# Attention outputs by query rows, with the softmax denominator as a 129th column of the product with the values, then transposed

## The chip, the cores and the metric

One Trainium2 chip; the program runs on 8 cores. The metric is the device time in microseconds of the slowest core.

## The reference

```python
xn = _layernorm(x)                                  # x: (4, 2048, 4096) f32
qkv = xn @ w_attn + b_attn                          # 32 heads of 128
scores = einsum('bqhd,bkhd->bhqk', q, k) / 128
scores = where(rel <= 0, scores + slopes * rel, -inf)
attn = softmax(scores)
out = einsum('bhqk,bkhd->bqhd', attn, v).reshape(B, S, 4096) @ w_proj + b_proj
dots = softmax(xn @ centroids.T / 0.1)              # 64 clusters
hits = dots > 0.01                                  # rows and clusters that are switched on
ffn = where(any(hits,1)[:,None] & any(hits,0)[assignments][None,:], xn @ weight.T + bias, 0)
return x + out + ffn
```

## The kernel before

Two cores share one of the four sequences. Even cores (role 0) own the first 10 tiles of 128 rows, odd cores (role 1) the last 6; an odd core also computes keys and values for all 16 tiles. Everything is kept with features on partitions and rows on the free axis. After layernorm and transposes, a loop over the 32 heads projects values, keys and queries (jobs of up to 4 row tiles, each 32 matmuls in four quarters); after each quarter ("slot" s) TensorE gets a little of the attention of the head before: one score tile (`qk`), one product with the values (`av`), a transpose of values, or a part of the cluster scores. ScalarE makes the exponentials. VectorE masks the diagonal blocks, sums the exponentials over keys in f32 (`take`), splits the sums in two bf16 halves (`split`), which TensorE adds over partitions with a matrix of ones (`den`), and takes the reciprocal of the whole 128 x 384 result (`normalise`). After the heads come the feed-forward and output projections, without attention beside them except for the last head. The engines run in order, so a late VectorE operation holds up whatever of TensorE waits for a later one.

Of the kernel before, what the change touches and what calls it, by code (L numbers as in the profile page):

```python
# [27 lines left out]
NBC = 34  # L28

# [14 lines left out]
class Role:  # L44
# [4 lines left out]
    own: list  # L49
    nct: int  # L50
# [7 lines left out]
    def __post_init__(self):  # L58
        self.nv, self.nq = len(self.groups), len(self.own)
        self.own0 = self.own[0][0]  # L60
        self.ow = 128 * sum(n for _, n in self.own)
        self.nj = 2 * self.nv + self.nq
        self.ns = 4 * self.nj
        self.jobs = NH * self.nj
        self.nob = len(self.scored) // 4

        self.steps = [(c, j) for c, (t, n) in enumerate(self.own) for j in range(t + n)]
        self.nst = len(self.steps)
        self.ends = [sum(1 for s in self.steps if s[0] <= c) for c in range(self.nq)]
        self.diag = [j >= self.own[c][0] for c, j in self.steps]  # L70
        self.ndiag = [sum(self.diag[:n + 1]) for n in range(self.nst)]

        self.order = [(0, i) for i in range(self.lead)]
        for i in range(32):
            self.order.append((1, i))
            if i + self.lead < 32:
                self.order.append((0, i + self.lead))

        at = [(s, g) for g, s in enumerate(self.vts)] + [(e + 5, self.nv + c) for c, e in enumerate(self.ends)]
        self.uses = [u for _, u in sorted(at)]  # L80
# [29 lines left out]


# [3 lines left out]
    Role(0, 10, LOW, LOW, 56, list(range(10)) + [8, 9], 20, (6, 12, 20), 28, 32, 3),  # L115
    Role(1, 16, LOW + HIGH, HIGH, 48, list(range(16)), 26, (6, 10, 14, 21, 25), 38, 5, 7),
# [7 lines left out]
def build_program():  # L124
# [21 lines left out]
    with es:  # L146
# [66 lines left out]
        def heads(b, r, e, s):  # L213
            b.kb.append(sb(f"kb{r.p}_{s}", [128, 128 * r.nt], BF16, e))
            b.vb.append(sb(f"vb{r.p}_{s}", [128, 128 * r.nt], BF16, e))
            b.qb.append(sb(f"qb{r.p}_{s}", [128, r.ow], BF16, e))

        def steps(b, r, e):
            i, w = r.p, 128 * max(n for _, n in r.own)
            b.eb = [sb(f"eb{i}_{s}", [128, w], BF16, e) for s in range(4)]  # L220
            b.acc = [sb(f"acc{i}_{s}", [128, w], F32, e) for s in range(2)]
            b.hi = sb(f"hi{i}", [128, 512], BF16, e)
            b.lo = sb(f"lo{i}", [128, 512], BF16, e)
            b.rec = sb(f"rec{i}", [128, 512], F32, e)
            b.on = [sb(f"on{i}_{s}", [128, w], BF16, e) for s in range(r.nq)]
# [75 lines left out]
        a_acc = sem("a_acc")  # L301
        a_hi = sem("a_hi")
        a_hl = sem("a_hl")
        a_av = sem("a_av")
        a_den = sem("a_den")
        a_on = sem("a_on")
        o_st = [sem(f"o_st{s}") for s in range(3)]
# [39 lines left out]
        def sync_program(sp, r, b):  # L347
# [16 lines left out]
            def store_o(a):  # L364
                for c in range(r.nq):
                    c0, c1 = r.cols(c)
                    sp.wait_ge(a_on, r.nq * a + c + 1)
                    sp.dma_start(out=ofm_st[a, :, c0:c1], in_=b.on[c][:, 0:c1 - c0]).then_inc(o_st[c], 16)

            def load_o(last):  # L370
                for c in range(r.nq):
                    sp.wait_ge(o_st[c], 16 * last)
                for q in range(8):
                    k1 = min(4 * q + 4, last)
                    sp.dma_start(out=b.ofm[:, 4 * q:k1, :],  # L375
                                 in_=ofm_st[4 * q:k1, :, 0:r.ow].rearrange("k p t -> p k t")).then_inc(s_of, 16)
# [110 lines left out]
        def tensor_program(pe, r, b):  # L487
# [89 lines left out]
            def qk(a, n):  # L577
                c, j = r.steps[n]
                t0, nt = r.own[c]
                m = r.nst * a + n  # L580
                if n == 0:
                    pe.wait_ge(g_ev, r.nj * (a + 1))
                if m >= 2:
                    pe.wait_ge(a_exp, m - 1)
                e0, e1 = max(j - t0, 0) * 128, nt * 128
                c0, c1 = r.cols(c)
                pe.matmul(s_ps[m % 2][:, e0:e1], b.kb[a % 2][:, j * 128:(j + 1) * 128],  # L587
                          b.qb[a % 2][:, c0 + e0:c1], start=True, stop=True).then_inc(a_qk, 1)

            def av(a, n):  # L590
                c, j = r.steps[n]
                t0, nt = r.own[c]
                m = r.nst * a + n
                d = r.nq * a + c
                pe.wait_ge(a_exp, m + 1)
                if r.diag[n]:
                    pe.wait_ge(a_msk, r.ndiag[-1] * a + r.ndiag[n])
                if n == 0:
                    pe.wait_ge(m_rd, r.muse(a, r.nv - 1) + 1)
                if j == 0 and d >= 2:  # L600
                    pe.wait_ge(a_on, d - 1)
                e0, e1 = max(j - t0, 0) * 128, nt * 128
                pe.matmul(o_ps[d % 2][:, e0:e1], b.vb[a % 2][:, j * 128:(j + 1) * 128], b.eb[m % 4][:, e0:e1],  # L603
                          start=(j == 0), stop=(j == t0 + nt - 1), skip_group_check=True).then_inc(a_av, 1)

            def den(a, c):
                w = 128 * r.own[c][1]
                pe.wait_ge(m_rd, r.muse(a + 1, r.nv + c))
                pe.wait_ge(a_hl, r.nq * a + c + 1)
                pe.matmul(m_ps[:, 0:w], ones[:], b.hi[:, 0:w], start=True, stop=False)  # L610
                pe.matmul(m_ps[:, 0:w], ones[:], b.lo[:, 0:w], start=False, stop=True).then_inc(a_den, 1)  # L611

            def scores(c, s):
                if s == 0:
                    pe.wait_ge(x_ld, 16 * (c + 1))

                    if c < 2:
                        pe.wait_ge(c_in, r.nob)
                    else:
                        pe.wait_ge(c_rd, c - 1)  # L620
# [29 lines left out]
            def side(it, s):  # L650
                a = it - 1
                if a >= 0:
# [4 lines left out]
                    for c, e in enumerate(r.ends):  # L657
                        if s == e + 5:
                            den(a, c)
# [33 lines left out]
            for k in range(n, 64):  # L693
                if r.order[k] == (1, 0):
                    pe.wait_ge(s_of, 16 * 8)
                    pe.wait_ge(a_on, r.nq * NH)
# [4 lines left out]
        def vector_program(dv, r, b):  # L701
# [3 lines left out]
            dv.memset(b.ccv[:, :, NCL:NCL + 1], 1.0 / DM)  # L705
            dv.wait_ge(s_cent, 16)
# [48 lines left out]
            def vcopy(h, g):  # L755
# [4 lines left out]
                dv.tensor_copy(b.vb[h % 2][:, t0 * 128:(t0 + n) * 128], mt_ps[:, 0:n * 128]).then_inc(m_rd, 1)  # L760
# [28 lines left out]
            evict(r.nt - 1)  # L789
            if r.p == 0:  # L790
                hits(1)
# [45 lines left out]
            def take(a, n):  # L837

                c, j = r.steps[n]
                t0, nt = r.own[c]  # L840
                m = r.nst * a + n
                d = r.nq * a + c
                e = b.eb[m % 4]
                e0, e1 = max(j - t0, 0) * 128, nt * 128
                dv.wait_ge(a_exp, m + 1)
                if r.diag[n]:
                    dv.tensor_tensor(e[:, e0:e0 + 128], e[:, e0:e0 + 128], tri[:], ALU.mult).then_inc(a_msk, 1)  # L847
                    dv.wait_ge(a_msk, r.ndiag[-1] * a + r.ndiag[n])
                if j == 0:
                    dv.tensor_copy(b.acc[d % 2][:, 0:e1], e[:, 0:e1]).then_inc(a_acc, 1)  # L850
                else:
                    dv.wait_ge(a_acc, m)
                    dv.tensor_tensor(b.acc[d % 2][:, e0:e1], b.acc[d % 2][:, e0:e1], e[:, e0:e1],  # L853
                                     ALU.add).then_inc(a_acc, 1)

            def split(a, c):
                d = r.nq * a + c
                w = 128 * r.own[c][1]
                dv.wait_ge(a_acc, r.nst * a + r.ends[c])
                if d > 0:  # L860
                    dv.wait_ge(a_den, d)
                dv.tensor_copy(b.hi[:, 0:w], b.acc[d % 2][:, 0:w]).then_inc(a_hi, 1)
                dv.wait_ge(a_hi, d + 1)
                dv.tensor_tensor(b.lo[:, 0:w], b.acc[d % 2][:, 0:w], b.hi[:, 0:w], ALU.subtract).then_inc(a_hl, 1)

            def normalise(a, c):
                d = r.nq * a + c
                w = 128 * r.own[c][1]
                dv.wait_ge(a_den, d + 1)
                dv.reciprocal(b.rec[:, 0:w], m_ps[:, 0:w]).then_inc(m_rd, 1)  # L870
                dv.wait_ge(m_rd, r.muse(a + 1, r.nv + c) + 1)
                dv.wait_ge(a_av, r.nst * a + r.ends[c])
                if a < NH - 1 or r.p == 0:
# [3 lines left out]
                else:  # L877
                    dst = b.ofm[:, NH - 1, r.cols(c)[0]:r.cols(c)[1]]
                dv.tensor_tensor(dst, o_ps[d % 2][:, 0:w], b.rec[:, 0:w], ALU.mult).then_inc(a_on, 1)
# [60 lines left out]
            def side(it, s):  # L940
                a = it - 1
                if a >= 0:
                    if s == 0:
                        table(a)
                    if 2 <= s <= r.nst + 1:
                        take(a, s - 2)
                    for c, e in enumerate(r.ends):
                        if s == e + 2:
                            split(a, c)
                        if s == e + 6:  # L950
                            normalise(a, c)
# [37 lines left out]
        def scalar_program(ac, r, b):  # L989
# [50 lines left out]
            def exps(a, n):  # L1040
                c, j = r.steps[n]
                t0, nt = r.own[c]
# [4 lines left out]
                if m >= 4:  # L1047
                    ac.wait_ge(a_av, m - 3)
                    ac.wait_ge(a_acc, m - 3)
# [187 lines left out]
```

## Time and profile before

| | |
|---|---|
| median of three runs | 3436.61 us (3436.05 to 3494.76) |
| the profiled execution, its own time / span of its slowest core (core 6) | 3438.74 us / 3436.6 us |
| TensorE busy, core 6 | 3163.3 us (92%) |
| VectorE / ScalarE busy, core 6 | 1629.0 us (47%) / 940.0 us (27%) |
| core 6: TensorE idle before L603 (`av`), ended by VectorE L847 (the mask) | 97.7 us |
| core 6: TensorE idle before L633 (sums of squares), ended by VectorE L815 | 62.8 us |
| core 6: VectorE sums of exponentials L853 / reciprocals L870 | 282.4 us in 576 / 270.7 us in 96, mean 2820 ns |
| core 6: VectorE L807, sums of squares, mean of one | 1911 ns |
| core 6: weight loads of TensorE, mean of one | 98 ns |
| core 1: TensorE busy from 400 to 2500 us | 2074.49 us of 2100 |

The profile is of one execution on the slowest core. Idle time of TensorE is put down to the operation that ended it. Matmuls overlap: each shows about 0.16 us more than it holds the engine, so the start of one to the start of the next tells its cost.

### The profile page before, as it was taken

The numbers are of one execution on the slowest core, as the hardware profiler recorded it, in microseconds if no ns is written. First come the engines' busy times: TensorE is split into PE (matmuls) and PEld (weight loads), VectorE is DVE, ScalarE is ACT, GpSimd is POOL, SyncE is SP. The second block draws the span as 40 slices with busy tenths as digits, with TensorE's granted clock in tenths as the row PEclk, the third lists the DMA queues.
The fourth block names the chain that finished last, engine by engine and source line by source line (L and its number), as shares of the span: only waits on it lengthen the run. The fifth ranks groups of instructions, "written<-read, shape, count | busy, mean of one in ns | idle before, by whom it ended". The sixth has DMA issues, their size and how long they took to land.

```text
span 3436.6 us, 57237 instructions; the slowest of 8 cores (3408.3 to 3436.6 us)
## 1 busy us (share of the span) xinstructions
PE 3163.3 (92%) x20003; PEld 1778.9 (52%) x20196; DVE 1629.0 (47%) x2654; ACT 940.0 (27%) x1665; POOL 369.3 (11%) x700
## 2 busy tenths in 40 slices
PE   2799999989998999899999999999999999999999
PEld 2555455545555555455555555555455555555555
DVE  5556666676666665766566656443222221111111
ACT  3334443444333433333333333222111110000000
POOL 0010111111011101110110111001011111111110
PEclk8899999999999999999999999999999999999999
DMA  6454544454445454545554554337766667766664
GB/s 188 112 90 77 92 77 84 76 92 78 80 78 92 76 83 78 84 77 89 79 83 77 90 79 68 56 61 190 185 138 138 138 136 152 136 141 134 138 138 99
DMA packets 162477, 357.41 MB, mean 104 GB/s; under 512 B 18704, under 2 KB 47376, under 8 KB 154896
## 3 DMA queue, kind: packets, MB, share of 16 engines
q0 software_dynamic: 100224, 226.54, 42.9%
q1 hardware_dynamic: 61968, 127.12, 11.5%
q8 instruction: 174, 2.85, 0.3%
q14 instruction: 111, 0.91, 0.1%
HBM read 527.65 MB, written 52.43 MB: 169 GB/s over the span
## 4 chain that ended last, share of the span: by engine, by line
PE 77%; DVE 12%; issue 6%; DMA 2%; ACT 2%; SPq 1%; DVEq 0%; ACTq 0%
PE g_ps L517 69%; DVE rec L870 5%; DVE part L807 3%; PE o_ps L603 2%; PE s_ps L587 2%; PE c_ps L623 1%; DMA xh<-x_ln 1%; ACT sq L1077 1%; DVE p_hi L813 1%; DMA y_st<-fb 1%; SPq L375 1%; DVE p_lo L815 1%; DVE eb L847 1%; DVE bnst L767 1%; DMA cstage<-cent_t 0%
## 5 line engine op out<-in xcount | busy, mean ns | idle before, releaser
L517 PE MATMUL g_ps<-xn_lo,w_b 128*128 128x384 bf16 (+1 forms) x6080 | 1184.0, 346 | 10.5 <-ACT fb L1069 7.0
L517 PE MATMUL g_ps<-xn_lo,w_a 128*128 128x384 bf16 (+1 forms) x6080 | 1182.3, 345 | 4.0 <-issue 0.7
L517 PEld LDWEIGHTS g_ps<-xn_lo,w_b 128*128 128x128 bf16 x6144 | 586.6, 98 | 470.7 <-issue 20.3
L517 PEld LDWEIGHTS g_ps<-xn_lo,w_a 128*128 128x128 bf16 x6144 | 585.6, 98 | 461.5 <-issue 10.5
L1057 ACT ACTIVATE eb<-s_ps,btab 128x128 bf16<-128x128 f32 (+2 forms) x944 | 404.7, 460 | 789.6 <-PE o_ps L603 450.1
L807 DVE TENSOR_REDUCE part<-sq 128x128 f32<-128x1024 bf16 x224 | 425.8, 1911 | 37.8 <-ACT sq L1077 36.6
L853 DVE TENSOR_TENSOR acc<-acc,eb 128x384 f32<-128x384 f32 (+2 forms) x576 | 282.4, 490 | 185.8 <-ACT eb L1057 127.1
L453 POOL DMA_DIRECT2D w_a<-w_all x320 | 169.8, 531 | 1467.0 <-PE g_ps L517 1444.2
L453 POOL DMA_DIRECT2D w_b<-w_all x320 | 169.7, 531 | 1362.3 <-PE g_ps L517 1314.3
L870 DVE RECIPROCAL rec<-m_ps 128x384 f32<-128x384 f32 (+1 forms) x96 | 270.7, 2820 | 59.1 <-PE m_ps L611 59.1
L603 PE MATMUL o_ps<-eb,vb 128*128 128x384 bf16 (+3 forms) x672 | 205.5, 306 | 97.7 <-DVE eb L847 97.7
L937 DVE SCALAR_TENSOR_TENSOR fb<-g_ps,bproj,fb 128x384 f32<-128x384 f32 (+1 forms) x96 | 63.6, 663 | 488.8 <-PE g_ps L517 480.2
L517 PE MATMUL g_ps<-ofm,w_b 128*128 128x384 bf16 (+1 forms) x1520 | 276.1, 343 | 0.8
L517 PE MATMUL g_ps<-ofm,w_a 128*128 128x384 bf16 (+1 forms) x1520 | 276.1, 343 | 0.8
L1077 ACT ACTIVATE sq<-xc 128x1024 bf16<-128x1024 bf16 x224 | 236.1, 1054 | 35.9 <-DVE part L807 35.9
L847 DVE TENSOR_TENSOR eb<-eb,tri 128x128 bf16<-128x128 bf16 x320 | 70.9, 222 | 358.8 <-ACT eb L1057 358.6
L922 DVE TENSOR_TENSOR fb<-fb,qselb 128x384 f32<-128x384 f32 (+1 forms) x96 | 57.8, 602 | 353.4 <-ACT fb L1069 353.4
L517 PEld LDWEIGHTS g_ps<-ofm,w_b 128*128 128x128 bf16 x1536 | 150.3, 98 | 126.6
L517 PEld LDWEIGHTS g_ps<-ofm,w_a 128*128 128x128 bf16 x1536 | 150.3, 98 | 126.7
L587 PE MATMUL s_ps<-qb,kb 128*128 128x384 bf16 (+3 forms) x672 | 205.8, 306 | 0.1
L1069 ACT ACTIVATE fb<-g_ps,maskedb,rs_sb 128x384 f32<-128x384 f32 (+1 forms) x96 | 67.7, 707 | 466.9 <-PE g_ps L517 449.5
L1016 ACT ACTIVATE qb<-g_ps,bq 128x384 bf16<-128x384 f32 (+1 forms) x96 | 59.2, 617 | 460.6 <-PE g_ps L517 459.0
(89 smaller groups left out, 1426.8 us busy)
## 6 DMA issues: line engine op xcount, KB each, us to landing
w_a<-w_all POOLq DMA_DIRECT2D x320, 256.0 KB, 5.7
w_b<-w_all POOLq DMA_DIRECT2D x320, 256.0 KB, 5.9
xc<-x_cent POOLq DMA_DIRECT2D x56, 1024.0 KB, 10.4
xh<-x_ln SPq DMA_DIRECT2D x40, 512.0 KB, 5.7
y_st<-fb SPq DMA_DIRECT2D x32, 640.0 KB, 7.1
fb<-y_st SPq DMA_DIRECT2D x32, 640.0 KB, 4.8
xres<-xoT SPq DMA_DIRECT2D x64, 192.0 KB, 3.7
outT<-fb SPq DMA_DIRECT2D x64, 192.0 KB, 3.3
```

The source lines that it names most:

```text
L453: po.dma_start(out=wring[t % 2][:, q * 1024:(q + 1) * 1024], in_=w_all[r.wtile(t), :, q * 1024:(q + 1) * 1024]).then_inc(w_ld[n % 8], 16)
L517: ins = pe.matmul(g_ps[jb % 2][:, 0:128 * n], wring[t % 2][:, kc * 128:(kc + 1) * 128], src[:, kc, c0:c0 + 128 * n], start=(kc == 0), stop ...
L587: pe.matmul(s_ps[m % 2][:, e0:e1], b.kb[a % 2][:, j * 128:(j + 1) * 128], b.qb[a % 2][:, c0 + e0:c1], start=True, stop=True).then_inc(a_qk, 1)
L603: pe.matmul(o_ps[d % 2][:, e0:e1], b.vb[a % 2][:, j * 128:(j + 1) * 128], b.eb[m % 4][:, e0:e1], start=(j == 0), stop=(j == t0 + nt - 1), ...
L807: dv.reduce_sum(b.part[:, q * 128:(q + 1) * 128], b.sq[q % 2][:].rearrange("p (k t) -> p t k", k=8), axis=AX.X).then_inc(c_pt, 1)
L847: dv.tensor_tensor(e[:, e0:e0 + 128], e[:, e0:e0 + 128], tri[:], ALU.mult).then_inc(a_msk, 1)
L853: dv.tensor_tensor(b.acc[d % 2][:, e0:e1], b.acc[d % 2][:, e0:e1], e[:, e0:e1], ALU.add).then_inc(a_acc, 1)
L870: dv.reciprocal(b.rec[:, 0:w], m_ps[:, 0:w]).then_inc(m_rd, 1)
L937: dv.scalar_tensor_tensor(f, g_ps[jb % 2][:, 0:c1 - c0], bproj[:, i:i + 1], f, ALU.add, ALU.add).then_inc(p_ev, 1)
L1057: ins = ac.activation(b.eb[m % 4][:, e0:e1], s_ps[m % 2][:, e0:e1], AF.Exp, bias=btab[a % 2][:, col:col + 1], scale=1.0)
L1069: ac.activation(b.fb[u % r.nfb][:, c0:c1], g_ps[jb % 2][:, 0:c1 - c0], AF.Identity, bias=maskedb[:, i:i + 1], scale=rs_sb[:, i:i + 1]).the ...
L1077: ac.activation(b.sq[q % 2][:], b.xc[:, q * 1024:(q + 1) * 1024], AF.Square).then_inc(c_sq, 1)
```

## The change

The product of a step is turned round. Before, a block of values was the stationary operand and up to 512 columns of exponentials moved past it. Now each 128 x 128 block of exponentials is stationary and 129 columns of values move: the 129th is 1, so the sum of exponentials falls out of the same product, for each query on its own partition. A step of three query tiles takes three matmuls, each with its own weight load, in place of one. Only the last of them, on the diagonal block, waits for the mask. The query tiles of a chunk lie 130 columns apart in PSUM. VectorE then takes the reciprocal of 128 x 3 numbers, multiplies, and TensorE transposes the normalised output back in 128 x 128 blocks, which VectorE copies out. The f32 sums, their splitting and the ones products are gone. Because 4 x 130 columns don't fit a bank, role 0 cuts its first chunk of 4 query tiles in two of 2, so its steps per head go from 21 to 23; role 1 keeps 29. The cluster scores now wait for the read of the tile before instead of the one before that.

```diff
 def av(a, n):
...
     pe.wait_ge(a_exp, m + 1)
-    if r.diag[n]:
-        pe.wait_ge(a_msk, r.ndiag[-1] * a + r.ndiag[n])
...
-        pe.wait_ge(a_on, d - 1)
-    pe.matmul(o_ps[d % 2][:, e0:e1], b.vb[a % 2][:, j * 128:(j + 1) * 128], b.eb[m % 4][:, e0:e1],
-              start=(j == 0), stop=(j == t0 + nt - 1), skip_group_check=True).then_inc(a_av, 1)
+        pe.wait_ge(a_nrm, d - 1)
+    for k in range(nt - 1, max(j - t0, 0) - 1, -1):
+        if j == t0 + k:
+            pe.wait_ge(a_msk, r.ndiag[-1] * a + r.ndiag[n])
+        ins = pe.matmul(o_ps[d % 2][:, VW * k:VW * k + 129], b.eb[m % 4][:, k * 128:(k + 1) * 128],
+                        b.vb[a % 2][:, j, 0:129], start=(j == 0 and k == nt - 1), stop=(j == t0 + k),
+                        skip_group_check=True)
+    ins.then_inc(a_av, 1)
-def den(a, c):
...
-    pe.matmul(m_ps[:, 0:w], ones[:], b.hi[:, 0:w], start=True, stop=False)
-    pe.matmul(m_ps[:, 0:w], ones[:], b.lo[:, 0:w], start=False, stop=True).then_inc(a_den, 1)
+def otrans(a, c):
+    pe.wait_ge(m_rd, r.muse(a + 1, r.nv + c))
+    pe.wait_ge(a_nrm, r.na * a + c + 1)
+    for k in range(r.att[c][1]):
+        ins = pe.transpose(mt_ps[:, k * 128:(k + 1) * 128], b.ont[:, k * 128:(k + 1) * 128], ident[:])
+    ins.then_inc(o_tr, 1)
...
-    if c < 2:
+    if c == 0:
         pe.wait_ge(c_in, r.nob)
     else:
-        pe.wait_ge(c_rd, c - 1)
+        pe.wait_ge(c_rd, c)
...
 # VectorE: take() and split() are gone
+def mask(a, n):
...
+    dv.wait_ge(a_exp, m + 1)
+    dv.tensor_tensor(e[:, e0:e0 + 128], e[:, e0:e0 + 128], tri[:], ALU.mult).then_inc(a_msk, 1)
+def normalise(a, c):
...
+    dv.wait_ge(a_av, r.nst * a + r.ends[c])
+    dv.reciprocal(b.rcp[:, 0:nt], o3[:, :, 128]).then_inc(a_rcp, 1)
+    dv.wait_ge(a_rcp, d + 1)
...
+    dv.tensor_tensor(on3, o3[:, :, 0:128], b.rcp[:, 0:nt].unsqueeze(2).to_broadcast([128, nt, 128]),
+                     ALU.mult).then_inc(a_nrm, 1)
+def ocopy(a, c):
+    dv.wait_ge(o_tr, d + 1)
...
+    dv.tensor_copy(dst, mt_ps[:, 0:w]).then_inc(m_rd, 1)
...
 # exps(), ScalarE
     if m >= 4:
         ac.wait_ge(a_av, m - 3)
-        ac.wait_ge(a_acc, m - 3)
...
-LOW = [(0, 4), (4, 3), (7, 3)] for the attention of role 0
+att = [(0, 2), (2, 2), (4, 3), (7, 3)]
```

In a head's slots, VectorE normalises a chunk 3 slots after the chunk's last step is numbered, TensorE transposes it at 5, and VectorE copies it at 6; before, the split stood at 2, the ones products at 5, the reciprocal and the multiplication at 6.

## Rows read from the trace of the kernel before

**Rows 1.** Spans and granted clock of two of the eight cores.

```profile
core 1: 3409.7 us, clock 0.987
...
core 6: 3436.6 us, clock 0.985
```

**Rows 2.** Waits of TensorE on core 1: total us, times, longest.

```profile
PE o_ps L603 <- DVE eb L847: 22.9, 25, 8.9
...
PE c_ps L633 <- DVE p_lo L815: 10.4, 24, 0.6
```

**Rows 3.** Timeline of TensorE on core 1: start, length, operation, count.

```profile
1004.32 0.33 PE L530 MATMUL mt_ps<-ident,vt 128*128 128x128 bf16 x3
1004.49 0.29 PE L623 MATMUL c_ps<-ccen,xc 128*128 128x65 bf16 x4
...
1018.58 0.33 PE L610 MATMUL m_ps<-hi,ones 128*128 128x384 bf16 x1
1018.74 0.33 PE L611 MATMUL m_ps<-lo,ones 128*128 128x384 bf16 x1
```

More of the change, by code:

```diff
@@ L28 @@
 NBC = 34
+VW = 130
 def _alibi_slopes(n_heads: int) -> np.ndarray:
@@ L49 @@
     own: list
+    att: list
     nct: int
@@ L58, in __post_init__ @@
     def __post_init__(self):
-        self.nv, self.nq = len(self.groups), len(self.own)
+        self.nv, self.nq, self.na = len(self.groups), len(self.own), len(self.att)
         self.own0 = self.own[0][0]
@@ L65, in __post_init__ @@
         self.nob = len(self.scored) // 4
-        self.steps = [(c, j) for c, (t, n) in enumerate(self.own) for j in range(t + n)]
+        self.steps = [(c, j) for c, (t, n) in enumerate(self.att) for j in range(t + n)]
         self.nst = len(self.steps)
-        self.ends = [sum(1 for s in self.steps if s[0] <= c) for c in range(self.nq)]
-        self.diag = [j >= self.own[c][0] for c, j in self.steps]
+        self.ends = [sum(1 for s in self.steps if s[0] <= c) for c in range(self.na)]
+        self.diag = [j >= self.att[c][0] for c, j in self.steps]
         self.ndiag = [sum(self.diag[:n + 1]) for n in range(self.nst)]
@@ L109, in cols, with acols @@
         return 128 * (t - self.own0), 128 * (t + n - self.own0)
+    def acols(self, c):
+        t, n = self.att[c]
+        return 128 * (t - self.own0), 128 * (t + n - self.own0)
 LOW = [(0, 4), (4, 3), (7, 3)]
@@ L114 @@
 ROLES = [
-    Role(0, 10, LOW, LOW, 56, list(range(10)) + [8, 9], 20, (6, 12, 20), 28, 32, 3),
-    Role(1, 16, LOW + HIGH, HIGH, 48, list(range(16)), 26, (6, 10, 14, 21, 25), 38, 5, 7),
+    Role(0, 10, LOW, LOW, [(0, 2), (2, 2), (4, 3), (7, 3)], 56, list(range(10)) + [8, 9], 20, (6, 12, 20), 28, 32, 3),
+    Role(1, 16, LOW + HIGH, HIGH, HIGH, 48, list(range(16)), 26, (6, 10, 14, 21, 25), 38, 5, 7),
 ]
@@ L214, in heads @@
             b.kb.append(sb(f"kb{r.p}_{s}", [128, 128 * r.nt], BF16, e))
-            b.vb.append(sb(f"vb{r.p}_{s}", [128, 128 * r.nt], BF16, e))
+            b.vb.append(sb(f"vb{r.p}_{s}", [128, VW * r.nt], BF16, e)[:].rearrange("p (t v) -> p t v", v=VW))
             b.qb.append(sb(f"qb{r.p}_{s}", [128, r.ow], BF16, e))
         def steps(b, r, e):
-            i, w = r.p, 128 * max(n for _, n in r.own)
+            i, w = r.p, 128 * max(n for _, n in r.att)
             b.eb = [sb(f"eb{i}_{s}", [128, w], BF16, e) for s in range(4)]
-            b.acc = [sb(f"acc{i}_{s}", [128, w], F32, e) for s in range(2)]
+            b.ont = sb(f"ont{i}", [128, w], BF16, e)
+            b.rcp = sb(f"rcp{i}", [128, 4], F32, e)
             b.hi = sb(f"hi{i}", [128, 512], BF16, e)
@@ L224, in steps @@
             b.rec = sb(f"rec{i}", [128, 512], F32, e)
-            b.on = [sb(f"on{i}_{s}", [128, w], BF16, e) for s in range(r.nq)]
+            b.on = [sb(f"on{i}_{s}", [128, w], BF16, e) for s in range(r.na)]
         def norm(b, r, e):
@@ L300, in build_program @@
         a_msk = sem("a_msk")
-        a_acc = sem("a_acc")
-        a_hi = sem("a_hi")
-        a_hl = sem("a_hl")
+        v_one = sem("v_one")
         a_av = sem("a_av")
-        a_den = sem("a_den")
-        a_on = sem("a_on")
-        o_st = [sem(f"o_st{s}") for s in range(3)]
+        a_rcp = sem("a_rcp")
+        a_nrm = sem("a_nrm")
+        o_tr = sem("o_tr")
+        o_st = [sem(f"o_st{s}") for s in range(4)]
         s_of = sem("s_of")
@@ L364, in store_o @@
             def store_o(a):
-                for c in range(r.nq):
-                    c0, c1 = r.cols(c)
-                    sp.wait_ge(a_on, r.nq * a + c + 1)
+                for c in range(r.na):
+                    c0, c1 = r.acols(c)
+                    sp.wait_ge(m_rd, r.muse(a + 1, r.nv + c) + 1)
                     sp.dma_start(out=ofm_st[a, :, c0:c1], in_=b.on[c][:, 0:c1 - c0]).then_inc(o_st[c], 16)
             def load_o(last):
-                for c in range(r.nq):
+                for c in range(r.na):
                     sp.wait_ge(o_st[c], 16 * last)
@@ L578, in qk @@
                 c, j = r.steps[n]
-                t0, nt = r.own[c]
+                t0, nt = r.att[c]
                 m = r.nst * a + n
@@ L585, in qk @@
                 e0, e1 = max(j - t0, 0) * 128, nt * 128
-                c0, c1 = r.cols(c)
+                c0, c1 = r.acols(c)
                 pe.matmul(s_ps[m % 2][:, e0:e1], b.kb[a % 2][:, j * 128:(j + 1) * 128],
@@ L591, in av @@
                 c, j = r.steps[n]
-                t0, nt = r.own[c]
+                t0, nt = r.att[c]
                 m = r.nst * a + n
-                d = r.nq * a + c
+                d = r.na * a + c
                 pe.wait_ge(a_exp, m + 1)
-                if r.diag[n]:
-                    pe.wait_ge(a_msk, r.ndiag[-1] * a + r.ndiag[n])
                 if n == 0:
                     pe.wait_ge(m_rd, r.muse(a, r.nv - 1) + 1)
+                    pe.wait_ge(v_one, 2)
                 if j == 0 and d >= 2:
-                    pe.wait_ge(a_on, d - 1)
-                e0, e1 = max(j - t0, 0) * 128, nt * 128
-                pe.matmul(o_ps[d % 2][:, e0:e1], b.vb[a % 2][:, j * 128:(j + 1) * 128], b.eb[m % 4][:, e0:e1],
-                          start=(j == 0), stop=(j == t0 + nt - 1), skip_group_check=True).then_inc(a_av, 1)
-            def den(a, c):
-                w = 128 * r.own[c][1]
+                    pe.wait_ge(a_nrm, d - 1)
[7 more added lines that the diff above has]
+            def otrans(a, c):
                 pe.wait_ge(m_rd, r.muse(a + 1, r.nv + c))
-                pe.wait_ge(a_hl, r.nq * a + c + 1)
-                pe.matmul(m_ps[:, 0:w], ones[:], b.hi[:, 0:w], start=True, stop=False)
-                pe.matmul(m_ps[:, 0:w], ones[:], b.lo[:, 0:w], start=False, stop=True).then_inc(a_den, 1)
+                pe.wait_ge(a_nrm, r.na * a + c + 1)
+                for k in range(r.att[c][1]):
+                    ins = pe.transpose(mt_ps[:, k * 128:(k + 1) * 128], b.ont[:, k * 128:(k + 1) * 128], ident[:])
+                ins.then_inc(o_tr, 1)
             def scores(c, s):
@@ L658, in side @@
                         if s == e + 5:
-                            den(a, c)
+                            otrans(a, c)
                 if 0 < it < NH and s in r.vts:
@@ L695, in tensor_program @@
                     pe.wait_ge(s_of, 16 * 8)
-                    pe.wait_ge(a_on, r.nq * NH)
+                    pe.wait_ge(m_rd, r.muse(NH, r.nv + r.na - 1) + 1)
                 for c in range(r.nq):
@@ L705, in vector_program @@
             dv.memset(b.ccv[:, :, NCL:NCL + 1], 1.0 / DM)
+            dv.memset(b.vb[0][:, :, 128:129], 1.0).then_inc(v_one, 1)
             dv.wait_ge(s_cent, 16)
@@ L759, in vcopy @@
                     dv.wait_ge(a_av, r.nst * (h - 1))
-                dv.tensor_copy(b.vb[h % 2][:, t0 * 128:(t0 + n) * 128], mt_ps[:, 0:n * 128]).then_inc(m_rd, 1)
+                dv.tensor_copy(b.vb[h % 2][:, t0:t0 + n, 0:128],
+                               mt_ps[:, 0:n * 128].rearrange("p (t v) -> p t v", v=128)).then_inc(m_rd, 1)
             for t in range(r.nt):
@@ L789, in vector_program @@
             evict(r.nt - 1)
+            dv.memset(b.vb[1][:, :, 128:129], 1.0).then_inc(v_one, 1)
             if r.p == 0:
@@ L835, in table @@
                 dv.tensor_scalar(btab[a % 2][:], base[:], SLOPES[a], None, ALU.mult).then_inc(a_tab, 1)
-            def take(a, n):
+            def mask(a, n):
                 c, j = r.steps[n]
-                t0, nt = r.own[c]
                 m = r.nst * a + n
-                d = r.nq * a + c
                 e = b.eb[m % 4]
-                e0, e1 = max(j - t0, 0) * 128, nt * 128
+                e0 = (j - r.att[c][0]) * 128
                 dv.wait_ge(a_exp, m + 1)
[L846 to L859, printed above, removed]
-                if d > 0:
[L861 to L872, printed above, removed]
+                dv.tensor_tensor(e[:, e0:e0 + 128], e[:, e0:e0 + 128], tri[:], ALU.mult).then_inc(a_msk, 1)
@@ new lines, in normalise @@
+            def normalise(a, c):
+                d = r.na * a + c
+                nt = r.att[c][1]
+                o3 = o_ps[d % 2][:, 0:VW * nt].rearrange("p (t v) -> p t v", v=VW)
+                on3 = b.ont[:, 0:128 * nt].rearrange("p (t v) -> p t v", v=128)
+                dv.wait_ge(a_av, r.nst * a + r.ends[c])
+                dv.reciprocal(b.rcp[:, 0:nt], o3[:, :, 128]).then_inc(a_rcp, 1)
+                dv.wait_ge(a_rcp, d + 1)
+                if d > 0:
+                    dv.wait_ge(o_tr, d)
+                dv.tensor_tensor(on3, o3[:, :, 0:128], b.rcp[:, 0:nt].unsqueeze(2).to_broadcast([128, nt, 128]),
+                                 ALU.mult).then_inc(a_nrm, 1)
@@ L873, in normalise @@
+            def ocopy(a, c):
+                d = r.na * a + c
+                w = 128 * r.att[c][1]
+                dv.wait_ge(o_tr, d + 1)
                 if a < NH - 1 or r.p == 0:
@@ L877, in normalise @@
                 else:
-                    dst = b.ofm[:, NH - 1, r.cols(c)[0]:r.cols(c)[1]]
-                dv.tensor_tensor(dst, o_ps[d % 2][:, 0:w], b.rec[:, 0:w], ALU.mult).then_inc(a_on, 1)
+                    dst = b.ofm[:, NH - 1, r.acols(c)[0]:r.acols(c)[1]]
+                dv.tensor_copy(dst, mt_ps[:, 0:w]).then_inc(m_rd, 1)
             def diagonals(n):
@@ L944, in side @@
                         table(a)
-                    if 2 <= s <= r.nst + 1:
-                        take(a, s - 2)
+                    if 2 <= s <= r.nst + 1 and r.diag[s - 2]:
+                        mask(a, s - 2)
                     for c, e in enumerate(r.ends):
-                        if s == e + 2:
-                            split(a, c)
+                        if s == e + 3:
+                            normalise(a, c)
                         if s == e + 6:
-                            normalise(a, c)
+                            ocopy(a, c)
                 if 0 < it < NH and s - 1 in r.vts:
@@ L1041, in exps @@
                 c, j = r.steps[n]
-                t0, nt = r.own[c]
+                t0, nt = r.att[c]
                 m = r.nst * a + n
```

## Prediction

> TensorE bounds the head loop on both kinds of core, but only the even ones lose much to VectorE. Core 6 idles 97.7 us before the value products (the mask comes late) and 62.8 us before the sums of squares; its work in order on VectorE, a reciprocal of 2820 ns among it, makes both late. Core 1 idles only 22.9 and 10.4 us there [rows 2], and ends just 27 us earlier [rows 1]. So the even cores gain most, and the odd ones set the new end.
>
> TensorE's own work hardly moves. Starts show 0.16 us for 384 columns, and 0.17 us for three transposes, which load weights afresh each time [rows 3]: 57 ns a block, so the weight load hides. On an odd core a head has 81 blocks of 129 columns and 6 transposes, an estimated 87 x 57 ns = 4.95 us, for 29 products and 4 ones products, about 11,904 columns at 0.42 ns = 5.0 us. That saves 0.1 us a head, 3 us in all. An even core saves about 0.4 us a head, since 2,560 columns of ones products fall to 10 transposes: some 12 us.
>
> VectorE loses the sums (282.4 us) and the large reciprocals (270.7 us) and gets small operations and one copy. The sums of squares, 1911 ns each, stay ahead of some masks and copies, and a transpose of values now waits for the copy of outputs, so I keep a quarter of the waits. Odd: 3409.7 - 3 - 25 = 3382 us. Even: 3436.6 - 12 - 120 = 3305 us. The odd cores end last.
>
> The strongest way to slower: the loads of exponentials don't hide, and each block costs the recorded 98 ns, 41 ns more; 81 x 32 blocks then add 106 us to the odd cores, 3488 us.
>
> I predict 3383 us, range 3368 to 3408. Faster by over 2%: 0.12; within 2%: 0.83; slower by over 2%: 0.05.

## The result: 3387.6 us, 1.4% faster, and the odd cores set the end

| | before | after |
|---|---|---|
| runs compared, us | 3431.08 to 3436.61 | 3384.74, 3387.6, 3390.84 |
| ratio, 95% interval | | 0.9864 [0.9841, 0.9886] |
| profiled execution, own time / slowest core | 3438.74 / 3436.6 us (core 6) | 3390.84 / 3389.0 us (core 7) |
| even cores, profiled execution | 3428.0 to 3436.6 us | 3276.5 to 3278.9 us |
| odd cores, profiled execution | 3408.3 to 3409.9 us | 3376.3 to 3389.0 us |

The program has executions in which one die, or both, is granted a lower clock; the medians over all runs hold some of them and are not used here. The even cores fell by some 152 us and the odd ones by 27 us (means of the compared runs: 3428.7 to 3276.2 us and 3408.3 to 3380.8 us; those of before are from six later runs of the same kernel). The kernel ended with an even core before and ends with an odd one now, so its time fell by 47 us: the 20 us by which the even cores had ended later, and the 27 us of the odd ones.

The cores of the changed kernel, spans and granted clock, which answer to [rows 1]:

```profile
core 0: 3277.0 us, clock 0.991
core 1: 3376.3 us, clock 0.988
...
core 6: 3278.5 us, clock 0.992
core 7: 3389.0 us, clock 0.985
```

Busy time on its page (core 7): VectorE is down to 26% of the span, and TensorE is busy for 96% of it.

```profile
PE 3241.2 (96%) x23587; PEld 2005.9 (59%) x23587; DVE 894.0 (26%) x1638; ACT 1131.9 (33%) x2128; POOL 363.5 (11%) x692
```

Where TensorE waits in the changed kernel: core 1, core 7, core 0 (total us, times, longest). The first answers to [rows 2]; L613 is the product with the values, L537 the transposes of values, L885 the copy of the transposed output.

```profile
core 1 of [0, 1, 2, 3, 4, 5, 6, 7], span 3376.3 us
...
PE o_ps L613 <- DVE eb L859: 7.6, 12, 3.7
...
core 7 of [0, 1, 2, 3, 4, 5, 6, 7], span 3389.0 us
...
PE o_ps L613 <- DVE eb L859: 15.2, 12, 11.4
...
core 0 of [0, 1, 2, 3, 4, 5, 6, 7], span 3277.0 us
...
PE mt_ps L537 <- DVE on L885: 44.9, 28, 1.9
```

On core 1 the mask waits went from 22.9 us in 25 places to 7.6 us in 12, and the wait of 10.4 us for the sums of squares is gone. On core 0 both of the old waits, shown below for the kernel before, are gone, and a new one of 44.9 us has come: a transpose of values needs the shared PSUM bank, and the copy of the previous output out of it is late.

```profile
core 0 of [0, 1, 2, 3, 4, 5, 6, 7], span 3428.0 us
...
PE o_ps L603 <- DVE eb L847: 97.6, 58, 2.4
PE c_ps L633 <- DVE p_lo L815: 62.8, 28, 2.6
```

The timeline of TensorE on core 1 after the change (start, length, operation, count) answers to [rows 3]:

```profile
1006.94 0.33 PE L594 MATMUL s_ps<-qb,kb 128*128 128x384 bf16 x1
1007.10 0.33 PE L613 MATMUL o_ps<-vb,eb 128*128 128x129 bf16 x3
1007.27 0.33 PE L622 MATMUL mt_ps<-ident,ont 128*128 128x128 bf16 x3
1007.44 1.46 PE L524 MATMUL g_ps<-xn_hi,w_a 128*128 128x384 bf16 x8
```

Three products of 129 columns, each with its own weight load, hold the engine for 0.17 us (1007.10 to 1007.27), where one of 384 columns held it for 0.16 us. The three output transposes take 0.17 us in place of the 0.32 us of two ones products. The Trainium skill, "TensorE: Matmul & The Clock Gate", part 2, section "Step-by-step: what each phase is for", says that the next weights are loaded behind the running product; here 57 ns a block agrees.

### The profile page after: what moved, and what is told of

The parts are those of the page before. It is cut to its first block, busy times and chain, and to the rows that moved or that the text cites. A ratio compares the mean times of both kernels' runs of the same rounds, so it can differ in the third digit from the quotient of the medians.

```text
span 3389.0 us, 62070 instructions; the slowest of 8 cores (3276.5 to 3389.0 us)
## 1 busy us (share of the span) xinstructions
PE 3241.2 (96%) x23587; PEld 2005.9 (59%) x23587; DVE 894.0 (26%) x1638; ACT 1131.9 (33%) x2128; POOL 363.5 (11%) x692
## 4 chain that ended last, share of the span: by engine, by line
PE 89%; DVE 4%; DMA 3%; issue 2%; ACT 1%; SPq 1%; DVEq 0%; ACTq 0%; POOL 0%; POOLq 0%
PE g_ps L524 78%; PE o_ps L613 4%; PE s_ps L594 4%; DVE part L823 1%; PE c_ps L635 1%; DMA xh<-x_ln 1%; DVE bnst L781 1%; DMA xres<-xoT 1%; PE mt_ps L537 1%; ACT sq L1082 1%; SPq L382 1%; DMA cstage<-cent_t 1%; PE t_ps L567 0%; DMA w_b<-w_all 0%; ACT xc L1033 0%
## 5 line engine op out<-in xcount | busy, mean ns | idle before, releaser
L524 PE MATMUL g_ps<-xn_hi,w_a 128*128 128x384 bf16 x4992 | 855.7, 327 | 0.0
L524 PEld LDWEIGHTS g_ps<-xn_hi,w_a 128*128 128x128 bf16 x4992 | 479.1, 98 | 299.8 <-issue 3.4
L524 PE MATMUL g_ps<-xn_lo,w_a 128*128 128x384 bf16 (+1 forms) x3072 | 614.0, 344 | 0.0
L524 PE MATMUL g_ps<-xn_lo,w_b 128*128 128x384 bf16 (+1 forms) x3072 | 612.1, 344 | 0.6 <-DMA w_b<-w_all 0.6
L524 PE MATMUL g_ps<-xn_hi,w_b 128*128 128x384 bf16 x3200 | 556.3, 326 | 0.0
L524 PEld LDWEIGHTS g_ps<-xn_hi,w_b 128*128 128x128 bf16 x3200 | 302.3, 98 | 181.1
L524 PEld LDWEIGHTS g_ps<-xn_lo,w_b 128*128 128x128 bf16 x3072 | 284.1, 98 | 204.5 <-issue 1.0
L524 PEld LDWEIGHTS g_ps<-xn_lo,w_a 128*128 128x128 bf16 x3072 | 284.5, 98 | 203.7 <-issue 2.1
L613 PE MATMUL o_ps<-vb,eb 128*128 128x129 bf16 x2592 | 302.5, 220 | 16.4 <-DVE eb L859 15.2
L524 PE MATMUL g_ps<-ofm,w_b 128*128 128x384 bf16 x1920 | 316.9, 326 | 0.0
L613 PEld LDWEIGHTS o_ps<-vb,eb 128*128 128x128 bf16 x2592 | 219.1, 98 | 137.2 <-issue 20.8
L460 POOL DMA_DIRECT2D w_a<-w_all x320 | 169.0, 528 | 1056.3 <-PE g_ps L524 1036.9
```

Source lines behind the costliest of these rows:

```text
L460: po.dma_start(out=wring[t % 2][:, q * 1024:(q + 1) * 1024], in_=w_all[r.wtile(t), :, q * 1024:(q + 1) * 1024]).then_inc(w_ld[n % 8], 16)
L524: ins = pe.matmul(g_ps[jb % 2][:, 0:128 * n], wring[t % 2][:, kc * 128:(kc + 1) * 128], src[:, kc, c0:c0 + 128 * n], start=(kc == 0), stop ...
L613: ins = pe.matmul(o_ps[d % 2][:, VW * k:VW * k + 129], b.eb[m % 4][:, k * 128:(k + 1) * 128], b.vb[a % 2][:, j, 0:129], start=(j == 0 and ...
```

## Why VectorE was late: its order of work in the kernel before

VectorE's timeline in the kernel before, on an odd core (first six rows) and on an even core (the rest): start, length, line, operation, idle before.

```profile
1005.11 1.21 DVE L853 TENSOR_TENSOR acc<-acc,eb 128x384 f32<-128x384 f32 x2
1006.51 1.90 DVE L807 TENSOR_REDUCE part<-sq 128x128 f32<-128x1024 bf16 x1
1008.58 0.43 DVE L813 CAST p_hi<-part 128x512 bf16<-128x512 f32 x1 [0.17 <-DVE part L807]
1009.11 0.69 DVE L815 TENSOR_TENSOR p_lo<-part,p_hi 128x512 bf16<-128x512 f32 x1
1009.72 0.22 DVE L847 TENSOR_TENSOR eb<-eb,tri 128x128 bf16<-128x128 bf16 x1
1010.11 0.56 DVE L853 TENSOR_TENSOR acc<-acc,eb 128x384 f32<-128x384 f32 x1 [0.17 <-DVE eb L847]
...
1034.45 3.35 DVE L870 RECIPROCAL rec<-m_ps 128x512 f32<-128x512 f32 x1
1038.04 0.69 DVE L879 TENSOR_TENSOR on<-o_ps,rec 128x512 bf16<-128x512 f32 x1 [0.24 <-DVE rec L870]
1038.65 0.21 DVE L847 TENSOR_TENSOR eb<-eb,tri 128x128 bf16<-128x128 bf16 x1
1039.04 0.43 DVE L853 TENSOR_TENSOR acc<-acc,eb 128x256 f32<-128x256 f32 x1 [0.17 <-DVE eb L847]
```

On the even core the mask (1038.65) stands behind a reciprocal of 3.35 us and its multiplication; TensorE's product with the values, ready since about 1036.9, started at 1039.01. On the odd core the mask stands behind 3.0 us for the sums of squares, and two additions of exponentials (1005.11) had run ahead of those. Two theories were put against each other. Theory A: the gain is VectorE's, its work no longer delays masks and sums of squares. Rival B: the gain is TensorE's, from products in place of ones products and from a mask wait that holds up only one block.

## Experiments

### Additions and reciprocals narrowed

```diff
-dv.tensor_tensor(b.acc[d % 2][:, e0:e1], ..., e[:, e0:e1], ALU.add)
+dv.tensor_tensor(b.acc[d % 2][:, e0:e0 + 1], ..., e[:, e0:e0 + 1], ALU.add)
...
-dv.reciprocal(b.rec[:, 0:w], m_ps[:, 0:w])
+dv.reciprocal(b.rec[:, 0:1], m_ps[:, 0:1])
```

> The kernel before, with TensorE's instructions untouched and VectorE relieved on all cores: the f32 additions of exponentials after a chunk's first step touch 1 column instead of up to 384 (the first step's copy adds 1 so that the sums stay positive), and the reciprocal takes 1 column instead of the whole width, so the softmax denominators are wrong. Theory A (the change gains because VectorE stops being late; TensorE's own work is nearly the same): TensorE's waits for the mask and for the sums of squares fall from 22.9 and 10.4 us to under 10 us together on the odd cores, which end near 3380 us; the even cores, 97.7 and 62.8 us of waits before, end at 3275 to 3310; time 3378 to 3395 us. Rival B (the gain is TensorE's: no ones products, shorter products): the odd cores stay above 3400 us, and the time too.

Measured: 3400.2 to 3402.6 us, ratio 0.9904 [0.9875, 0.9933]; odd cores 3397.2 us on average, even cores 3244.2 us. Neither theory is settled by it. The time lies above 3400 us, where rival B had put it, and the odd cores ended between the two forecasts, 11 us earlier and not 28. (The three compared runs of the kernel before that were made beside this one give the odd cores 3406.5 us, so the gain is 9 to 11 us.) The even cores gained more than theory A had said. On the odd cores the waits, forecast at under 10 us, were still there (core 1):

```profile
PE o_ps L611 <- DVE eb L857: 17.1, 25, 7.3
PE c_ps L641 <- DVE p_lo L825: 8.4, 24, 0.7
```

VectorE's timeline of this kernel on core 1 shows what kept the second of them alive:

```profile
1036.32 0.16 DVE L867 TENSOR_TENSOR acc<-acc,eb 128x1 f32<-128x1 f32 x1 [0.17 <-DVE eb L857]
1036.65 0.36 DVE L876 CAST hi<-acc 128x384 bf16<-128x384 f32 x1 [0.17 <-DVE acc L867]
1037.12 0.56 DVE L878 TENSOR_TENSOR lo<-acc,hi 128x384 bf16<-128x384 f32 x1
1037.59 3.73 DVE L817 TENSOR_REDUCE part<-sq 128x128 f32<-128x1024 bf16 x2
1041.50 0.43 DVE L823 CAST p_hi<-part 128x512 bf16<-128x512 f32 x1 [0.17 <-DVE part L817]
1042.03 0.69 DVE L825 TENSOR_TENSOR p_lo<-part,p_hi 128x512 bf16<-128x512 f32 x1
```

The split of the sums (1036.65 to 1037.59) still pushed back two reductions of squares that then ran without a gap, and TensorE waited 0.39 us for the halves. An addition of a single column still took 0.16 us and 0.17 us for the wait on the one before. The experiment had left a part of the suspected cause in.

### Reciprocal alone, additions alone

The kernel before with only one of the two edits above in each.

> The kernel before with only the reciprocal cut to 1 column (2.8 us less of VectorE per chunk); the additions stay whole; the outputs are scaled wrongly. If the reciprocal makes the masks late: on even cores it runs just ahead of the next chunk's diagonal masks, so their mask waits fall from 97.7 us to under 40 and their spans by 70 to 110 us; on the odd cores the reciprocal is not near the masks, so they keep most of their 22.9 us and end at 3398 to 3408 us, which is then the time. If the additions are the cause instead: the even cores keep over 60 us of mask waits.

> The kernel before with only the additions of exponentials cut to 1 column after each chunk's first step (whose copy adds 1); the reciprocal stays whole; the denominators are wrong. If the additions cause the odd cores' waits: mask and sums-of-squares waits there fall from 33 us to 10 to 15 us and the odd cores end at 3380 to 3392 us, while the even ones keep over half of their 160 us and still end last, above 3350 us. If the reciprocal causes the odd cores' waits: they end above 3398 us here.

| | time | even cores, mean | odd cores, mean |
|---|---|---|---|
| before | | 3428.7 us | 3408.3 us |
| only the reciprocal narrowed | 3413.66 us | 3262.9 us | 3408.0 us |
| only the additions narrowed | 3422.75 us | 3418.7 us | 3399.1 us |

Waits of core 0 with the reciprocal narrowed, then with the additions narrowed:

```profile
PE o_ps L611 <- DVE eb L857: 16.5, 28, 1.1
...
PE c_ps L641 <- DVE p_lo L825: 0.2, 1, 0.2
```

```profile
PE o_ps L611 <- DVE eb L857: 82.4, 60, 2.0
PE c_ps L641 <- DVE p_lo L825: 62.8, 28, 2.6
```

Each of the two is a single run. The wide reciprocal is the even cores' delay: 166 us of their time, more than the 70 to 110 that were expected, since it made the sums of squares late too. On the odd cores it is worth nothing and the additions 7 to 9 us. The forecast of 3380 to 3392 us for them missed: 21.1 us of waits stayed on core 1 (13.8 for the mask, 7.3 for the sums of squares) and not 10 to 15, and 3399.1 us lies where the rival had put it (above 3398). But the rival's cause, the reciprocal, is excluded by the other run, in which the odd cores stayed at 3408.0 us; what was left of VectorE's work is the reason seen above. The first row is also the critical path in plain view: the even cores lost 166 us and the kernel's time fell only to 3413.66 us, where the odd cores had been all along.

### Masks only: sums and split left out

```diff
-dv.tensor_tensor(b.acc ... ALU.add)             # and the first step's copy
-split(a, c)                                     # hi, lo
-ac.wait_ge(a_acc, m - 3)                        # ScalarE's wait for the sums
...
-pe.matmul(m_ps[:, 0:w], ones[:], b.hi[:, 0:w], ...); pe.matmul(..., b.lo[:, 0:w], ...)
+pe.matmul(m_ps[:, 0:w], ones[:], b.flat[:, 0:w], ...); pe.matmul(..., b.flat[:, 0:w], ...)
-dv.reciprocal(b.rec[:, 0:w], m_ps[:, 0:w])
+dv.reciprocal(b.rec[:, 0:1], m_ps[:, 0:1])
```

> The kernel before with the sums of exponentials and their splitting left out of VectorE altogether (the two ones products stay and read a constant tile of ones) and the reciprocal cut to 1 column; so the denominators are wrong. TensorE's products are those of the kernel before, in form, count and order; VectorE keeps the masks, the 1-column reciprocal and the multiplication. After the first runs, in which narrower additions and reciprocals took only about 12 us from the odd cores and left 25 us of waits there (the split and a fixed cost per addition still stood ahead of the halves of the sums of squares and of the masks): Theory A says those waits are VectorE's all the same, so here they fall to under 14 us together, the odd cores end at 3378 to 3387 us and the time is 3382 to 3391 us, as with the change. Rival B (the missing 20 us are TensorE's new form of products, or the mask wait held only by the last block): the odd cores end above 3391 us.

Measured: 3390.7 to 3393.6 us in the compared runs, ratio 0.9883 [0.9858, 0.9908]; odd cores 3388.2 us on average, even cores 3237.1 us. Cores of the profiled execution, and core 1's wait:

```profile
core 0: 3236.5 us, clock 0.990
core 1: 3386.6 us, clock 0.986
...
core 7: 3389.0 us, clock 0.986
```

```profile
PE o_ps L603 <- DVE eb L848: 18.6, 25, 10.0
```

With TensorE's products as before, taking the work off VectorE alone gives the odd cores 20 of the 27 us that the change gave them, and the time comes to within 6 us of the changed kernel's. The wait for the sums of squares is gone. The forecasts missed narrowly: two of the three times lie 2 to 3 us above the range. The odd cores ended 1 us above theirs on average, below the 3391 us of rival B, and the waits, 14.1 to 18.6 us, passed the 14 that were expected, because one long wait of 5.5 to 10.0 us, which has another origin (below), is in them. The other 7 us of the odd cores are taken up by the next experiment.

### The mask wait put back ahead of all blocks

```diff
+if r.diag[n]:
+    pe.wait_ge(a_msk, r.ndiag[-1] * a + r.ndiag[n])
 for k in range(nt - 1, max(j - t0, 0) - 1, -1):
-    if j == t0 + k:
-        pe.wait_ge(a_msk, r.ndiag[-1] * a + r.ndiag[n])
```

> The changed kernel with the wait for the mask put back ahead of all blocks of a diagonal step, instead of ahead of the diagonal block alone. Results stay right. If holding back only the last block is a good part of the gain: the odd cores have waits for the mask in about 24 places again, 8 us more, and end 8 us later or more. If it is not (VectorE is in time with the masks anyway): at most 0.11 us (two blocks) more in each of some 25 waits, under 4 us; odd cores end at 3376 to 3386 us, time 3384 to 3393 us.

Measured: 3386.95 to 3389.73 us, ratio to before 0.9871 [0.9846, 0.9896]; odd cores 3382.8 us on average, 2 us above the changed kernel. Waits of core 1:

```profile
PE o_ps L612 <- DVE eb L858: 13.7, 25, 5.8
```

The waits are back in 25 places, but at about 0.33 us each (13.7 less the long one of 5.8, by 24). Holding back only the last block is worth about 2 us, no more than runs of one kernel differ.

### Ones products put back into the changed kernel

```diff
 def otrans(a, c):
...
+    pe.matmul(m_ps[:, 0:w], ones[:], b.ont[:, 0:w], start=True, stop=False)
+    pe.matmul(m_ps[:, 0:w], ones[:], b.ont[:, 0:w], start=False, stop=True)
     for k in range(r.att[c][1]):
```

> The changed kernel with two products of ones with the normalised output put back on TensorE ahead of each chunk's output transposes (their result is overwritten by the transposes, the outputs stay right). By the spacing of starts they cost 2 x 0.16 us a chunk: on an odd core 2 chunks x 32 heads x 0.32 = 21 us, on an even one about 25 us. Theory A2 (the odd cores are bound by TensorE without slack after the change): odd cores end 18 to 24 us later, time about 3408 us. Rival (TensorE has slack left that absorbs them): under 8 us, time below 3396 us.

Measured: 3407.84 and 3409.41 us; odd cores 3405.6 us on average, 25 us more than the changed kernel; even cores 3306.1 us, 30 us more. Waits of core 1:

```profile
PE o_ps L613 <- DVE eb L862: 13.8, 12, 10.0
```

TensorE has no slack left on the odd cores: what is added to it arrives at the end in full. The 25 us, just above the 18 to 24 expected, are the 21 of the products and about 3 of the same long wait (mask waits of 13.3 us on the average of the four odd cores against 10.2). On an even core the expectation of 25 us was too low: 2 x 1,280 columns a head at 0.42 ns are 34 us, of which 30 showed, as its waits for the output copy fell from 44.9 to 38.7 us (core 0).

## Why the prediction was right in its time, and where its steps missed

The main cause of the gain is that VectorE, which works in order, no longer holds up TensorE. With TensorE's products left as they were and only the sums of exponentials, their splitting and the wide reciprocals taken off VectorE, the kernel took 3390.7 to 3393.6 us, against 3427 to 3438 before and 3384.7 to 3390.8 with the whole change. That gave the odd cores 20 of their 27 us; of the other 7, about 2 go with holding back only the last block of a step, 3 to 4 with TensorE's own work, and the rest with a long wait that differs from run to run. What held the even cores up is the wide reciprocal, in order ahead of masks and sums of squares; what held the odd ones up is the additions and the splitting of the sums.

- **The odd cores would set the new end.** Right. They idled little before (22.9 and 10.4 us on core 1), the even ones much (97.6 and 62.8 us on core 0). When only the reciprocal was narrowed, the even cores lost 166 us and the time fell only to 3413.66 us. Of the even cores' 152 us of gain, about 105 lay behind the odd cores' new end and brought nothing.
- **TensorE's own work would hardly move: 3 us less on an odd core, 12 on an even one.** Borne out. Three blocks of 129 columns with fresh weights take 0.17 us where one product of 384 took 0.16, and three transposes 0.17 us where two ones products took 0.32. With the mask wait put back ahead of all blocks of a step, the changed kernel's odd cores still ended 5 us earlier than those of the kernel that had only VectorE relieved (3382.8 against 3388.2 us), though both wait for the mask in 25 places; 2 us of that are shorter waits, so 3 to 4 us are left for TensorE. The even cores ended 39 us later than with VectorE alone relieved, while the change gives them a new wait that by the estimate of the next section costs 49 us, so there TensorE saves about 10. The forecast's own figures give less than it rounded them to: 4.96 against 5.0 us a head is 1 us on an odd core, and 65 blocks at 57 ns in place of 9,600 columns is 10 us on an even one.
- **The strongest way to slower, that each block would cost the 98 ns recorded for a weight load.** It didn't happen: 57 ns a block. The 98 ns is the length of the record of a load, and loads run behind products.
- **A quarter of the waits would stay.** On core 1 7.6 of 33.3 us stayed, on core 7 15.2 of 34.7: a quarter to under a half. On the average of the four odd cores the waits fell from 33.7 to 10.2 us, 23 us less, against the term of 25. The size was a guess that came out partly by luck: what stayed is not what the forecast kept. It had kept masks behind sums of squares and transposes behind copies, but of the 10.2 us 6.4 are one wait behind a late load of residual rows, 3.4 to 11.4 us long, which it doesn't mention (next section).
- **The even cores would end at 3305 us.** This term was mis-sized: they ended at 3276 us. Eight of the 29 us come from starting at the slowest even core's 3436.6 us, where their usual span is 3428.7. The rest is the price of a wait, which was taken as the idle time shown. With only VectorE relieved and TensorE's products unchanged, core 0's 160.4 us of waits vanished and the even cores ended 192 us earlier. In the changed kernel core 0 lost 115.5 us of waits; at that price they are worth 138 us, which with TensorE's 10 is nearly all of the 152.
- **A transpose of values would wait for the copy of outputs.** It was counted inside the quarter without a number of its own. It is now the wait that is left in the head loop of the even cores: 44.9 us in 28 places on core 0, 1.6 us each, 28% of the old 160.4. It costs the kernel nothing while the odd cores end 105 us later.

The time of 3383 us that was predicted lies 5 us below the measured 3387.6: the sum was made from core 1, while the time goes by the slowest of four odd cores (3382.9 to 3389.0 us in three runs).

## What to carry to other kernels

Where cores have different roles, read the waits of each role before pricing a change: the new time is that of the role that ends last after it. Here the even cores' 152 us brought only the 20 us by which they had ended later, the odd cores' 27 us did the rest, and the kernel gained 47. A vector engine at 47% busy can still bind the matrix engine, through one long operation that stands in order ahead of a short one that a product waits for; look at what precedes the late operation, not at the load. An experiment that makes operations narrower leaves their fixed cost and their chain in place (0.16 us and 0.17 us here), so to price their absence, take them out.

## What the runs showed of the hardware that was not expected

**A wait costs more than its idle column.** On the even cores 160.4 us of idle time, in 86 waits (core 0), were worth 192 us when VectorE's work alone was taken away and the products stayed unchanged. Each product's record runs about 0.16 us past the start of the next, so the idle shown behind it is short by that much: 86 x 0.16 = 14 us, an estimate. The odd cores bear it out: there the same edit took away 17.0 us of idle in 24 waits, and they ended 20.1 us earlier, where 17.0 + 24 x 0.16 is 20.8. On the even cores the granted clock is a further part. Core 0 before: the product that ended a wait of 2.22 us, then stretches of TensorE around it (from and to, length, busy, products, granted clock, DMA share, GB/s).

```profile
798.67 0.24 PE L633 MATMUL c_ps<-ones,p_hi 128*128 128x1 bf16 x4 [2.22 <-DVE p_lo L815]
```

```profile
796.00:800.00 4.00, 1.78 (x18) 1.00 0.88 173
800.00:804.00 4.00, 4.00 (x17) 0.57 0.42 95
804.00:808.00 4.00, 4.00 (x26) 1.00 0.39 52
```

In the stretch behind the wait the clock was near the lower of its two levels (1.2 and 2.4 GHz), and 17 products began where 26 did in the next. On the average of the even cores it was 0.989 before and 0.991 with VectorE relieved; what is missing to 1, times the span, is 38 us before and 29 us after. So an estimated 9 us of the 192 are the clock's. The last 9 or so stay open.

**The reciprocal is priced by its columns.** VectorE took 2552 ns for 128 x 384 and 176 ns for 128 x 3, while a copy of 384 columns took 356 ns. The Trainium skill, "VectorE: DVE Perf Modes", in the section "First, the fixed hardware budget", explains reciprocals by an iterative divide with a repeat count of 8. No run here shows the repeats; what the runs show is the slope, 2376 ns for 381 more columns or 6.2 ns a column. Queries on partitions, with one denominator each, turn 384 columns into 3.

**One long wait that stands in every kernel.** The last head's attention on an odd core runs beside the first feed-forward jobs. VectorE of core 7 in the changed kernel:

```profile
2716.83 0.56 DVE L928 TENSOR_TENSOR fb<-fb,qselb 128x384 f32<-128x384 f32 x1 [0.34 <-ACT fb L1074]
2730.84 0.56 DVE L931 TENSOR_TENSOR fb<-fb,xres 128x384 f32<-128x384 f32 x1 [13.45 <-DMA xres<-xoT]
2731.32 0.22 DVE L859 TENSOR_TENSOR eb<-eb,tri 128x128 bf16<-128x128 bf16 x1
```

It waits 13.45 us for a load of residual rows, issued behind the loads of the stored attention outputs, and the mask stands behind that addition; TensorE lost 11.4 us, and some 3 us more behind it, while the clock stood at its lower level: the next eight products took 2.51 us from start to start (2731.91 to 2734.42), where eight took 1.30 us from 2738.05 on.

```profile
2731.91 2.72 PE L524 MATMUL g_ps<-xn_hi,w_a 128*128 128x384 bf16 x8
2734.42 0.53 PE L594 MATMUL s_ps<-qb,kb 128*128 128x384 bf16 x1
...
2738.05 1.46 PE L524 MATMUL g_ps<-xn_hi,w_a 128*128 128x384 bf16 x8
2739.35 0.33 PE L594 MATMUL s_ps<-qb,kb 128*128 128x384 bf16 x1
```

```profile
2731.00:2738.00 7.00, 6.32 (x25) 0.51 0.11 29
2738.00:2744.00 6.00, 6.00 (x49) 1.00 0.13 37
```

The same wait was 3.7 us on core 1 of that run, 8.9 us on core 1 before, and 10.0 us on core 1 with only VectorE's sums, splitting and wide reciprocals taken away. Its length differs from core to core and run to run, and it is the largest single wait of the changed kernel's head loop on the cores that end last. No run tried to move that load.
